# The first layer norm of a Perceiver block: transposing the centred x and scaling it after the transpose

### Which function is being tuned?

```python
def _layernorm(x, axis=-1, eps=1e-05):
    m = jnp.mean(x, axis=axis, keepdims=True)
    v = jnp.var(x, axis=axis, keepdims=True)
    return (x - m) / jnp.sqrt(v + eps)

def _L0_xattn_ref(enc_outputs, dec_outputs):
    a_t = jnp.einsum('bed,btd->bet', enc_outputs, dec_outputs)
    a_t = jax.nn.softmax(a_t, axis=-1)
    c_t = jnp.einsum('bet,bed->btd', a_t, enc_outputs)
    return c_t

x = x + _L0_xattn_ref(ctx_1024, _layernorm(x, axis=-1))
x = x + _L0_attn_ref(_layernorm(x, axis=-1), L0_attn_w_attn, ...)   # causal, 16 heads
x = x + _L0_ffn_ref(_layernorm(x, axis=-1), L0_ffn_W, ...)
```

### What does the change do?

ScalarE computes mean - x in two halves once the statistics are there, while GpSimd computes the power. TensorE turns these halves, and then turns rstd, broadcast over the free axis, into an array that holds rstd of each latent along the columns in every partition. ScalarE and VectorE copy one turned half each to SBUF, and VectorE multiplies each by -1 and by the spread rstd into `query_t`. The scores of step 0 go by chunk (four tiles of chunk 0, then four of chunk 1), each chunk behind its own semaphore. Two products of zeros are dropped ahead of the scores: one 512 columns wide, one 256. The second norm keeps its old path.

```diff
-            def turn_normed(n):
+            def turn_normed():
...
+            def turn_x0():
+                for c in range(DC):
+                    pe.wait_ge(x0_centred, c + 1)
+                    pe.matmul(turn[c][:, 0:P], minus_centred[:, c * P:(c + 1) * P], ident[:], start=True, stop=True,
+                              is_transpose=True, skip_group_check=True).then_inc(x0_turned, 1)
+                pe.wait_ge(rstd_ready, 1)
+                pe.matmul(rstd_spread, rstd[:].to_broadcast([P, P]), ident[:], start=False, stop=True,
+                          is_transpose=True, skip_group_check=True).then_inc(rstd_turned, 1)
...
-                for t in range(n):
+                if s == 0:
                     for c in range(DC):
-                        if s == 0 and t == 0 and c == 1:
-                            pe.wait_ge(turn_copied, 1)
-                        last = pe.matmul(into[:, t * P:(t + 1) * P], cols_ring[:, slot * STEP + t, c, :],
-                                         query_t[:, c, :], start=(c == 0), stop=(c == DC - 1))
+                        pe.wait_ge(query_ready, c + 1)
+                        for t in range(n):
+                            last = pe.matmul(into[:, t * P:(t + 1) * P], cols_ring[:, slot * STEP + t, c, :],
+                                             query_t[:, c, :], start=(c == 0 and t == 0), stop=(c == DC - 1),
+                                             skip_group_check=True)
+                else:
+                    for t in range(n):
+                        for c in range(DC):
...
             keep_warm(2, width=2)
-            keep_warm(WARM_X)
+            keep_warm(WARM_X - 1)
+            turn_x0()
             keep_warm(1, width=2)
-            turn_normed(0)
-            keep_warm(1, width=2)
-
-            pe.wait_ge(turn_copied_first, 1)
...
+            def centre_x0():
+                act.wait_ge(stats_ready, 1)
+                for c in range(DC):
+                    half = slice(c * P, (c + 1) * P)
+                    act.activation(minus_centred[:, half], x0[:, half], ACT.Identity, bias=mean_var[:, 0:1], scale=-1.0)\
+                       .then_inc(x0_centred, 1)
+                act.wait_ge(x0_turned, 1)
+                act.copy(minus_centred_t[:, 0, :], turn[0][:, 0:P]).then_inc(x0_turn_copied, 1)
...
-            copy_turn(0, query_t)
+            centre_x0()
...
-                if n == 2:
+                if n != 1:
                     return
...
+            def finish_query():
+                dve.wait_ge(x0_turned, 2)
+                dve.tensor_copy(minus_centred_t[:, 1, :], turn[1][:, 0:P]).then_inc(x0_turn_copied_last, 1)
+                dve.wait_ge(rstd_turned, 1)
+                dve.wait_ge(x0_turn_copied, 1)
+                dve.wait_ge(x0_turn_copied_last, 1)
+                for c in range(DC):
+                    dve.scalar_tensor_tensor(query_t[:, c, :], minus_centred_t[:, c, :], -1.0, rstd_spread,
+                                             ALU.mult, ALU.mult).then_inc(query_ready, 1)
...
-            copy_turn(0, query_t)
+            finish_query()
```

More of the change, by code:

```diff
@@ L69, in perceiver_kernel @@
         normed = sb("normed", [P, D])
+        minus_centred = sb("minus_centred", [P, D])
+        minus_centred_t = sb("minus_centred_t", [P, DC, P])
         normed_t = sb("normed_t", [P, DC, P])
@@ L129, in perceiver_kernel @@
         turn = [bank[5], bank[6]]
+        rstd_spread = bank[2][:, 3 * P:4 * P]
         slice_banks = [[0, 1, 2, 3], [4, 5, 6, 7]]
@@ L159, in perceiver_kernel @@
         turn_copied_first = sem("turn_copied_first")
+        x0_centred = sem("x0_centred")
+        x0_turned = sem("x0_turned")
+        x0_turn_copied = sem("x0_turn_copied")
+        x0_turn_copied_last = sem("x0_turn_copied_last")
+        rstd_turned = sem("rstd_turned")
+        query_ready = sem("query_ready")
         scores_ready = sem("scores_ready")
@@ L313, in _ @@
         def _(pe):
-            def turn_normed(n):
+            def turn_normed():
                 for c in range(DC):
-                    pe.wait_ge(normed_ready, DC * n + c + 1)
-                    pe.matmul(turn[c][:, 0:P], normed[:, c * P:(c + 1) * P], ident[:], start=(n == 0), stop=True,
+                    pe.wait_ge(normed_ready, c + 1)
+                    pe.matmul(turn[c][:, 0:P], normed[:, c * P:(c + 1) * P], ident[:], start=False, stop=True,
                               is_transpose=True, skip_group_check=True).then_inc(turned, 1)
+            def turn_x0():
[6 more added lines that the diff above has]
+                          is_transpose=True, skip_group_check=True).then_inc(rstd_turned, 1)
             def score(s):
@@ L329, in score @@
                     pe.wait_ge(probs_ready, s - len(scores) + 1)
-                for t in range(n):
+                if s == 0:
                     for c in range(DC):
-                        if s == 0 and t == 0 and c == 1:
-                            pe.wait_ge(turn_copied, 1)
-                        last = pe.matmul(into[:, t * P:(t + 1) * P], cols_ring[:, slot * STEP + t, c, :],
-                                         query_t[:, c, :], start=(c == 0), stop=(c == DC - 1))
+                        pe.wait_ge(query_ready, c + 1)
[6 more added lines that the diff above has]
+                        for c in range(DC):
+                            last = pe.matmul(into[:, t * P:(t + 1) * P], cols_ring[:, slot * STEP + t, c, :],
+                                             query_t[:, c, :], start=(c == 0), stop=(c == DC - 1))
                 last.then_inc(scores_ready, 1)
@@ L412, in _ @@
             mask_scores(1, 3)
-            turn_normed(1)
-            pe.wait_ge(turn_copied_first, 2)
+            turn_normed()
+            pe.wait_ge(turn_copied_first, 1)
             def project_keys(n):
@@ L418, in project_keys @@
                     if n == 0 and c == 1:
-                        pe.wait_ge(turn_copied, 2)
+                        pe.wait_ge(turn_copied, 1)
                     last = pe.matmul(k_ps[n], wqk_sb[:, c, DC + n, :], normed_t[:, c, :], start=False,
@@ L542, in _, with copy_turn @@
         def _(act):
-            def copy_turn(n, dst):
-                act.wait_ge(turned, DC * n + 1)
-                act.copy(dst[:, 0, :], turn[0][:, 0:P]).then_inc(turn_copied_first, 1)
+            def centre_x0():
[6 more added lines that the diff above has]
+                act.copy(minus_centred_t[:, 0, :], turn[0][:, 0:P]).then_inc(x0_turn_copied, 1)
+            def copy_turn():
+                act.wait_ge(turned, 1)
+                act.copy(normed_t[:, 0, :], turn[0][:, 0:P]).then_inc(turn_copied_first, 1)
             def split_rows(s):
@@ L592, in _ @@
             act.copy(low_rank[:], low_rank_ps[:]).then_inc(low_rank_copied, 1)
-            copy_turn(1, normed_t)
+            copy_turn()
             def copy_queries(c):
@@ L670, in layer_norm, with copy_turn @@
                                       ALU.subtract, ALU.mult).then_inc(normed_ready, 1)
-            def copy_turn(n, dst):
-                dve.wait_ge(turned, DC * n + 2)
-                dve.tensor_copy(dst[:, 1, :], turn[1][:, 0:P]).then_inc(turn_copied, 1)
+            def finish_query():
[7 more added lines that the diff above has]
+                                             ALU.mult, ALU.mult).then_inc(query_ready, 1)
+            def copy_turn():
+                dve.wait_ge(turned, 2)
+                dve.tensor_copy(normed_t[:, 1, :], turn[1][:, 0:P]).then_inc(turn_copied, 1)
             dve.memset(warm[:], 0.0).then_inc(warm_ready, 1)
```

### Where does the old version spend its time?

How to read it: one execution, slowest core, us unless ns; L and a number is a source line. 1 busy time by engine, 2 the same in 40 slices (tenths; PEclk the granted TensorE clock), 3 DMA queues, 4 the chain that set the end, 5 groups by cost and what they waited for, 6 DMA issues and landing times.

```text
span 103.3 us, 2268 instructions
## 1 busy us (share of the span) xinstructions
PE 97.9 (95%) x744; PEld 86.5 (84%) x744; DVE 76.0 (74%) x216; ACT 69.9 (68%) x269; POOL 65.5 (63%) x48
## 2 busy tenths in 40 slices
PE   5898999999999999999999999999999999997990
PEld 1387999999999999999999999999999884975660
DVE  0412749999999998977778877779779746699641
ACT  4016498899999899976688666786668603679520
POOL 6402679989999989997667966669768102404020
PEclk9999999999999999999999999999999999999999
DMA  3899999999999999999999999995000000000001
GB/s 67 317 414 411 411 411 411 405 408 409 405 409 408 403 408 413 408 411 409 403 408 408 414 404 407 391 377 179 0 0 6 0 0 0 0 0 0 6 0 51
DMA packets 8746, 27.86 MB, mean 270 GB/s; under 512 B 1120, under 2 KB 1824, under 8 KB 8736
## 3 DMA queue, kind: packets, MB, share of 16 engines
q1 hardware_dynamic: 8736, 27.73, 68.5%
HBM read 27.59 MB, written 0.13 MB: 268 GB/s over the span
## 4 chain that ended last, share of the span: by engine, by line
PE 84%; DMA 7%; ACT 3%; SPq 2%; DVE 1%; issue 0%
PE bank L334 39%; PE bank L346 21%; PE bank L349 10%; DMA cols_ring<-ctx_cols_dram 7%; ACT head_exp L618 3%; PE bank L355 1%; PE bank L476 1%; PE bank L420 1%; PE bank L466 1%; PE bank L537 1%; PE bank L521 1%; PE bank L401 1%; PE bank L426 1%; PE bank L517 1%; PE bank L370 1%; SPq L229 1%
## 5 line engine op out<-in xcount | busy, mean ns | idle before, releaser
L290 POOL TENSOR_TENSOR rows_split<-rows_ring,rows_split 128x1024 fp32r<-128x1024 f32 (+1 forms) x25 | 58.5, 2341 | 17.3 <-ACT rows_split L555 17.3
L334 PE MATMUL bank<-query_t,cols_ring 128*128 128x128 f32 x392 | 47.8, 276 | 0.4 <-DMA cols_ring<-ctx_cols_dram 0.4
L334 PEld LDWEIGHTS bank<-query_t,cols_ring 128*128 128x128 f32 x392 | 45.7, 191 | 2.0 <-DMA cols_ring<-ctx_cols_dram 0.8
L566 ACT ACTIVATE bank<-bank,neg_max 128x128 f32<-128x128 f32 x98 | 31.8, 355 | 9.5 <-DVE neg_max L699 9.4
L346 PE MATMUL bank<-rows_split,probs 128*128 128x512 f32 x92 | 34.6, 412 | 0.0
L555 ACT CAST rows_split<-rows_ring 128x1024 fp32r<-128x1024 f32 (+1 forms) x25 | 26.4, 1055 | 7.7 <-DMA rows_ring<-ctx_rows_dram 7.6
L716 DVE SCALAR_TENSOR_TENSOR probs<-bank,inv_sums,probs 128x128 fp32r<-128x128 f32 x98 | 27.7, 345 | 0.9
L349 PE MATMUL bank<-rows_split,probs 128*128 128x256 f32 x92 | 25.5, 278 | 0.0
L699 DVE TENSOR_REDUCE neg_max<-bank 128x4 f32<-128x512 f32 (+1 forms) x25 | 16.8, 670 | 9.3 <-PE bank L334 9.3
L346 PEld LDWEIGHTS bank<-rows_split,probs 128*128 128x128 f32 x92 | 17.3, 188 | 3.0
L349 PEld LDWEIGHTS bank<-rows_split,probs 128*128 128x128 f32 x92 | 17.4, 189 | 0.0
(11 more groups left out here) (102 smaller groups left out, 65.8 us busy)
## 6 DMA issues: line engine op xcount, KB each, us to landing
cols_ring<-ctx_cols_dram SPq DMA_DIRECT2D x24, 512.0 KB, 14.2
rows_ring<-ctx_rows_dram SPq DMA_DIRECT2D x24, 512.0 KB, 14.9
wqk_sb<-w_qk_dram SPq DMA_DIRECT2D x1, 512.0 KB, 11.2
cols_ring<-ctx_cols_dram SPq DMA_DIRECT2D x1, 256.0 KB, 10.8
rows_ring<-ctx_rows_dram SPq DMA_DIRECT2D x1, 256.0 KB, 11.7
wv_sb<-w_v_dram SPq DMA_DIRECT2D x1, 256.0 KB, 11.5
wproj_sb<-w_proj_dram SPq DMA_DIRECT2D x1, 256.0 KB, 10.4
wffn_sb<-w_ffn_dram SPq DMA_DIRECT2D x1, 256.0 KB, 9.6
```

The costliest lines, as they stand in the source:

```text
L290: pool.tensor_tensor(rows_split[:, b, 0:n, 1, :], rows_ring[:, slot * STEP:slot * STEP + n, :], rows_split[:, b, 0:n, 0, :].bitcast(F32), ...
L334: last = pe.matmul(into[:, t * P:(t + 1) * P], cols_ring[:, slot * STEP + t, c, :], query_t[:, c, :], start=(c == 0), stop=(c == DC - 1))
L566: last = act.activation(on[:, t * P:(t + 1) * P], on[:, t * P:(t + 1) * P], ACT.Exp, bias=neg_max[:, b, t:t + 1], accum_out=sums[b][:, t:t ...
```

### How long did it take before?

| what | value |
|---|---|
| time, median of 3 runs | 104.73 us (104.4 to 104.88) |
| the profiled execution's own time, and its span | 105.02 us, 103.3 us |
| TensorE busy (matmul) | 97.9 us, 95% of the span |
| VectorE / ScalarE / GpSimd busy | 74% / 68% / 63% |
| chain that ended last, by engine | PE 84%, DMA 7%, ACT 3% |
| one product of VectorE on 128x128 with a PSUM operand (L716) | 345 ns mean |
| granted clock of TensorE | 0.998 |

### What was predicted before the run?

The prediction took the cols 2 load, then TensorE working without a gap from step 2, to set the time. Changes at the start only alter 0.42 us of idle time and sum to 0, giving 104.7 us, range 104.3 to 105.2 us.

### Did it help?

Slower: a run takes 1.5% more time than it did.

| | before | after |
|---|---|---|
| median of 4 executions | 104.61 us (104.40 to 104.88) | 106.17 us (105.32 to 106.57) |
| ratio, 95% interval | | 1.015 (1.0114 to 1.0185) |
| span of the profiled execution | 103.3 us | 104.3 us |
| first weighted sum begins (chain of waits) | 15.75 us | 16.77 us |
| TensorE idle until a load of `cols_ring` | 0.42 us | none |

The kernel is 1.56 us slower by the medians.

A forecast was written before the change was run, and what follows sets the result against it.

The forecast's parts named there:

- That the first scores are not on the path: Stretch before the first scores: the chain that ended last runs from the cols 2 load to step 2's scores at 9.85 us.
- a load held TensorE up at step 2: Step 2: TensorE, done with steps 0 and 1, idled 0.42 us for the cols 2 load, whose landing should stay put.
- The start of the scores: First scores of step 0: begin near 5.45 us instead of 5.53 us, good to some 0.3 us either way.
- the sum: Way to the query: halves end near 4.3 us, rstd's turn near 5.05 us, first chunk near 5.4 us, second near 5.75 us.
- The clock: TensorE in steps 0 and 1: lower level, from 768 fewer columns of zeros, named only as a way to about 108 us.
- the slower outcome: Whole kernel: slower by over 0.5%, chance 0.10.
- the strongest way to it: Steps 0 and 1 at TensorE's lower clock: 3.90 us become about 7.8 us, 3.3 us beyond the slack; kernel about 108 us.
- the 0.6 us of slack: Steps 0 and 1, ahead of step 2's load: room for delay of 0.6 us before the end moves.

### Why was the prediction wrong?

**The main cause.** The change takes away products of zeros that kept TensorE busy ahead of the first scores, and leaves it idle there. In part of the executions its clock then is still at the lower of its two levels when the scores of step 0 begin, and comes up only at their end: the 16 products of step 0 took 3.75 us in place of about 1.95 us, at 421 ns each in place of 275 ns (one product overlaps the next), and the first weighted sum began 1.02 us later than in the profiled execution of before, which the span kept to the end. Counted over all runs, "late" being an execution over 105.2 us (none lies between 105.02 and 105.32 us):

| kernel | columns of zeros between the masks and the scores | late |
|---|---|---|
| before | 2,048 | 0 of 76 |
| after, 768 columns put back behind the turn of rstd | 2,048 | 0 of 22 |
| after, 768 columns put back ahead of the turn | 2,048 | 1 of 10 |
| after, step 0 tile by tile | 1,280 | 7 of 24 |
| after | 1,280 | 7 of 16 |
| before, 768 columns fewer | 1,280 | 5 of 10 |
| after, 1,024 columns fewer still | 256 | 6 of 6 |

Ten of these executions were profiled. In the four late ones step 0 took 3.67 to 3.75 us; in five of the others 2.02 to 2.54 us, and in the one of the kernel before steps 0 and 1 took 3.90 us together. The amount of work ahead of the scores seems to count for more than an idle stretch right ahead of them: with 2,048 columns and 0.75 us idle there one execution of ten was late, with 1,280 columns five of ten of the kernel before, whose profiled late one had no idle time there. With ten executions each this is not settled.

**That the first scores are not on the path.** The prediction read from the chain of waits that a load held TensorE up at step 2, and that a start up to about 0.6 us later would cost nothing. That holds for the one execution it was read from, at 105.02 us, the slowest of the 76 of the kernel before. In the other nine profiled executions, late or not, no load of `cols_ring` stands in the chain. With the zeros put back behind the turn of rstd (104.40 us) the load of step 2, issued at 2.64 us as before, took 6.2 us in place of 7.16 us; it was there ahead of TensorE, and the chain went through the new way to the query. In all ten the span ends 87.4 to 87.6 us after the first weighted sum begins, so whatever delays that delays the end. With the zeros put back the scores of step 0 began at 5.87 us, 0.34 us later than before, and the medians were alike (104.46 against 104.49 us); but 15 of 48 executions of the kernel before beside it took less than the fastest of its 22 (104.37 us), down to 104.09 us. So a later start seems to cost up to 0.3 us where the loads come early; no run tests this by itself.

**The start of the scores.** It was put at 5.45 us, by durations of busy time laid end to end; it was 5.85 us in the profiled run of the change and 5.70 us in an execution of it with the clock up. Mis-sized was the start of VectorE's product with the spread rstd: the sum has it near 5.05 us, right behind the turn of rstd, but VectorE first copies the second half itself (from 4.98 us, 0.29 us), and its product began at 5.42 us. From there to the first score were 0.43 us, about the 0.40 us of the sum. The medians show no cost of this.

**The clock.** This is the step that failed. The prediction took it as the likeliest case that 768 columns of zeros fewer leave the clock as it was, gave the slower outcome 0.10, and had named as the strongest way to it a clock at the lower level in steps 0 and 1, with 108 us. The mechanism is that one, but its likelihood was far too low and its size too high: it held through step 0 alone, not through two steps. In 12 further executions of the change the three late ones (106.10 to 106.52 us) lay some 1.9 us above the other nine (104.29 to 104.64 us), near the 1.73 us that step 0 lost (3.75 us in place of 2.02 us). Only against the profiled execution of before did 1.10 us of it come back, since that one had waited for loads in steps 1 to 4 (8.27 us against 7.17 us). The trace of before held a sign that the clock had little to spare:

```profile
1.04 1.89 PE L365 MATMUL bank<-warm 128*128 128x512 bf16 x4 [1.04 <-DVE warm L677]
3.22 1.27 PE L365 MATMUL bank<-warm 128*128 128x256 bf16 x5
5.27 0.27 PE L365 MATMUL bank<-warm 128*128 128x256 bf16 x1
```

Its first four zeros, 2,048 columns, took 1.89 us, while the five ahead of the turn, 1,792 columns, took 1.27 us, so it came up among these, between 3.22 and 4.5 us, not long ahead of the first score at 5.53 us; and the change removes work from just that stretch.

The Trainium skill says in "TensorE: Matmul & The Clock Gate" (Part 1, "What's actually happening") that the default is the slow level and that "activity releases the throttle". By that rule fewer zeros leave the clock down longer; the runs agree, from 0 of 76 late executions of the kernel before, with 2,048 columns, to 6 of 6 with 256.

**What the rest of the change does.** Nothing that the medians show. In 12 further executions of the change nine took 104.29 to 104.64 us, beside 104.43 us median for the kernel before (ratio of the executions without the late clock 1.0003, 0.9988 to 1.0019). Scores of step 0 by chunk or tile by tile gave the same two groups in like shares (7 of 16 and 7 of 24 late).

**What stays open.** All four executions that made the result were late, and of 12 later ones three were. With 7 of 16 as the share, four out of four come by chance in about 1 of 27 cases (7/16 to the fourth power); with the share of the later 12 alone, 3 of 12, in 1 of 256. So chance accounts for it poorly, and whether the chip or the time of the run shifts the share wasn't settled. The median of 106.17 us thus holds the full price of a late clock; over all 16 executions the median of the change lies near 104.6 us.

### What carries over to other kernels?

Before dropping products of zeros, or letting an engine's wait grow ahead of a dense stretch of TensorE, look where the clock comes up in the trace: if it does so just before the stretch, the zeros are on the path though nothing waits for them. Slack read from one profiled execution is that execution's: the load that held TensorE up in the one of 105.02 us came about 1 us sooner in one of 104.40 us, and step 0 at the lower level took 1.8 us more, three times the 0.6 us of slack that had been read. And where executions fall into two groups, count them: four executions and a narrow interval can all lie in one group.

### What did the runs show of the hardware?

The same instructions at the same places ran at either level from one execution to the next: the turn of rstd took 0.42 us in one execution of the change and 0.27 us in another, with the same work ahead of it on TensorE. The granted clock reads 1.00 in both, in every stretch of the first 10 us; here only the durations of equal products tell the levels apart (421 and 275 ns for a product, 333 and 192 ns for its weight load), and that these are the levels of 1.2 and 2.4 GHz is read from the pace of step 0, 0.234 us for a product (3.75 us / 16) against 0.126 us (2.02 us / 16).

Idle time right ahead of the scores does not decide it alone. With step 0 tile by tile, two executions of the same code had the turn of rstd and the last zeros at 0.42 us each and then 0.74 us of idle time; step 0 took 2.02 us in one and 3.68 us in the other. With no idle time there and the clock still low, it took 2.54 us in the change with 768 columns of zeros put back behind the turn of rstd, and 3.67 us in the kernel before with 768 columns fewer.
